# Rotated queries and keys by swapping rows with transfers, and experts behind step 5 of the last batch

## The diff under test

Ahead of the live batches, at b = -2, all four products stay. For every later batch only q and k are made (in steps 7 and 11, half A); VectorE multiplies each by cos and by a sin table that now carries the signs, and four transfers per matrix (turn_pairs) swap blocks of 32 partitions of the product with sin, which GpSimd then adds. For that the order of the head dimensions over the partitions changes. GpSimd splits q in step 8 and k in step 12, where it did both in step 12. Row sends: two a step in the last two batches, fewer in the second halves of the two batches before. The experts come behind step 5 of the last batch, where they came behind step 3; result loads and combinations follow by two steps and one.

```diff
 USES = [
...
-    (4, "A", "out", -1), (4, "B", "v1", 2), (5, "A", "maxT", 2), (6, "A", "ctxT", 0), (9, "A", "maxT", 3),
-    (10, "A", "ctxT", 1), (10, "B", "q", 2), (11, "A", "qrot", 2), (11, "B", "k", 2), (12, "A", "krot", 2),
+    (4, "A", "out", -1), (4, "B", "v1", 2), (5, "A", "maxT", 2), (6, "A", "ctxT", 0), (7, "A", "q", 2), (8, "A", "qrot", 2), (9, "A", "maxT", 3),
+    (10, "A", "ctxT", 1), (11, "A", "k", 2), (12, "A", "krot", 2),
...
-        if (_b, _s) > (ROUTE + 1, ROUTED_AT - STEPS) and (_s < 12 or _b >= B - 2):
-            _m = min((2, 2, 2, 1)[_s % NT], 2 * TILES - _n)
+        if (_b, _s) > (ROUTE + 1, ROUTED_AT - STEPS):
+            _m = min(2 if _b >= B - 2 else ((2, 2, 2, 1) if _s < 8 else (0, 0, 1, 1))[_s % NT], 2 * TILES - _n)
...
-EXPERTS_AT = 3
+EXPERTS_AT = 5
...
+    if kind in ("qrot", "krot"):
+        return b == -2
...
+            def turn_pairs(qk, b):
+
+                wait(sp, misc_emptied, use_no(b - 2, "qk"[qk], 2, 0) + 1)
+                sp.wait_ge((q_split, k_split)[qk], b)
+                for i in range(4):
+                    to, of = 32 * i, 32 * (i ^ 1)
+                    sp.dma_start(rest[to:to + 32, qk, :], rope_b[of:of + 32, qk, :]).then_inc(
+                        (q_turned, k_turned)[qk], 16)
...
+                if (b, s) == (-1, 3) or s == 7 and 0 <= b < B - 2:
+                    turn_pairs(0, b + 2)
+                if (b, s) == (-1, 3) or s == 11 and 0 <= b < B - 2:
+                    turn_pairs(1, b + 2)
                 if s == 7 and 0 <= b + 1 < E:
                     load_expert(b + 1, d)
...
-                    dst = (rope_a if kind in "qk" else rope_b)[:, 0 if kind[0] == "q" else 1, :]
-                    nc.vector.tensor_tensor(dst, bank(b, kind), (cos_sb if kind in "qk" else sin_sb)[:],
-                                            ALU.mult).then_inc(misc_emptied, 1)
...
+                    nc.vector.tensor_tensor(rope_a[:, qk, :], filled, cos_sb[:], ALU.mult)
+                    nc.vector.tensor_tensor(rope_b[:, qk, :], filled, sin_sb[:], ALU.mult).then_inc(misc_emptied, 1)
...
-                i = STEPS * (b - B + 1) + s - 2 * NT
+                i = STEPS * (b - B + 1) + s - 2 * NT - 1
...
+            def split_at(b):
+                return (9, 10) if b < 0 else (8, 12)
...
-                if s == (12 if b >= 0 else 9) and 1 <= b + 2 < B:
...
+                if s in split_at(b) and 1 <= b + 2 < B:
+
+                    base, qk = seq_at[("s", b, s)], split_at(b).index(s)
...
+                    a, r = rope_a[:, qk, :], rest[:, qk, :]
+                    wait(pool, (q_turned, k_turned)[qk], at(4 * 16 * (b + 2), 4 * 16, d))
+                    link(nc.gpsimd.tensor_tensor(a, a, r, ALU.add), base, 1, d)
...
-    cos_t, sin_t = (np.tile(np.repeat(f(angle), 2 * PAIRS, axis=0), (2, 1)).astype(np.float32)
+    cos_t, sin_t = (np.tile(np.repeat(f(angle), PAIRS, axis=0), (4, 1)).astype(np.float32)
                     for f in (np.cos, np.sin))
+    sin_t.reshape(2, 2, HALF // 2, L)[:, 1] *= -1
...
-        return lay(np.asarray(w).reshape(PAIRS, 2, HD, D), 3, 1, 2, 0).reshape(D, D)
+        return lay(np.asarray(w).reshape(PAIRS, 2, HD // 2, 2, D), 4, 1, 3, 2, 0).reshape(D, D)
```

More of the change, by code:

```diff
@@ L237, in block_kernel @@
         rows_kept = sem("rows_kept")
+        q_turned, k_turned = sem("q_turned"), sem("k_turned")
         late_made, late_turned, late_copied, late_logits, logits_kept = (
@@ L528, in step @@
                 if (b, s) == (-1, 8):
-                    pe.wait_ge(misc_emptied, ORDER[(b, "krot", 2)] + 1)
+                    pe.wait_ge(misc_emptied, ORDER[(b, "k", 2)] + 1)
                     late_rows()
@@ L841, in rotated_weights @@
                 for src, dst in ((wqT, wqr), (wkT, wkr)):
-                    s2, d2 = (a[:].rearrange("p (n two h) -> p n two h", two=2, h=PAIRS) for a in (src, dst))
-                    nc.vector.tensor_scalar(d2[:, :, 0, :], s2[:, :, 1, :], -1.0, None, ALU.mult)
-                    last = nc.vector.tensor_copy(d2[:, :, 1, :], s2[:, :, 0, :])
+                    s2, d2 = (a[:].rearrange("p (hh two m) -> p hh two m", hh=2, two=2) for a in (src, dst))
+                    for two in (0, 1):
+                        last = nc.vector.tensor_scalar(d2[:, :, two, :], s2[:, :, 1 - two, :], -1.0, None, ALU.mult)
                 last.then_inc(rot_made, 1)
@@ L901, in shared @@
                 else:
-                    if kind == "q" and b + rel >= 1:
-                        dve.wait_ge(k_split, at(b + rel, 1, d))
-                    dst = (rope_a if kind in "qk" else rope_b)[:, 0 if kind[0] == "q" else 1, :]
-                    nc.vector.tensor_tensor(dst, bank(b, kind), (cos_sb if kind in "qk" else sin_sb)[:],
-                                            ALU.mult).then_inc(misc_emptied, 1)
-                    if b == -2 and kind in ("qrot", "krot"):
-                        dve.wait_ge(misc_emptied, ORDER[(-2, kind, 2)] + 1)
-                        split(0 if kind == "qrot" else 1)
+                    if kind in "qk" and b + rel >= 1:
+                        dve.wait_ge((q_split, k_split)["qk".index(kind)], at(b + rel, 1, d))
+                    qk, filled = "qk".index(kind[0]), bank(b, kind)
+                    if b == -2:
+                        dst, table = (rope_a, cos_sb) if kind in "qk" else (rope_b, sin_sb)
+                        nc.vector.tensor_tensor(dst[:, qk, :], filled, table[:], ALU.mult).then_inc(misc_emptied, 1)
+                        if kind in ("qrot", "krot"):
+                            dve.wait_ge(misc_emptied, ORDER[(-2, kind, 2)] + 1)
+                            split(qk)
+                        return
+                    nc.vector.tensor_tensor(rope_a[:, qk, :], filled, cos_sb[:], ALU.mult)
+                    nc.vector.tensor_tensor(rope_b[:, qk, :], filled, sin_sb[:], ALU.mult).then_inc(misc_emptied, 1)
             def step(b, s, d):
@@ L1159, in _ @@
                         tot += M_LINKS
-                    if (bb, ss) == (-1, 9) or ss == 12 and 2 <= bb + 2 < B:
-                        seq_at[("s", bb)] = tot
-                        tot += 2 * S_LINKS
+                    if ss in split_at(bb) and 1 <= bb + 2 < B:
+                        seq_at[("s", bb, ss)] = tot
+                        tot += S_LINKS
             PER = GROUPS * M_LINKS + 2 * S_LINKS
@@ L1186, in step @@
                 if s == 1 and 0 <= b + 1 < B:
-                    wait(pool, misc_emptied, use_no(b - 1, "krot" if b <= 0 else "v1", 2, d) + 1)
+                    wait(pool, misc_emptied, use_no(b - 1, {-1: "krot", 0: "k"}.get(b, "v1"), 2, d) + 1)
                     if b >= 1:
@@ L1203, in step @@
                     send(SENDS[(b, s)])
-                if s == (12 if b >= 0 else 9) and 1 <= b + 2 < B:
[L1206 to L1218, removed]
+                if s in split_at(b) and 1 <= b + 2 < B:
+                    base, qk = seq_at[("s", b, s)], split_at(b).index(s)
+                    wait(pool, (q_written, k_written)[qk], at(2 * len(RUNS) * 16 * (b + 2), 2 * len(RUNS) * 16, d))
+                    wait(pool, misc_emptied, use_no(b, "k" if b == -1 else "qk"[qk], 2, d) + 1)
+                    a, r = rope_a[:, qk, :], rest[:, qk, :]
+                    wait(pool, (q_turned, k_turned)[qk], at(4 * 16 * (b + 2), 4 * 16, d))
+                    link(nc.gpsimd.tensor_tensor(a, a, r, ALU.add), base, 1, d)
+                    link(nc.gpsimd.tensor_copy(parts[:, qk, 0, :], a), base, 2, d)
+                    link(nc.gpsimd.tensor_tensor(r, a, parts[:, qk, 0, :], ALU.subtract), base, 3, d)
+                    link(nc.gpsimd.tensor_copy(parts[:, qk, 1, :], r), base, 4, d)
+                    nc.gpsimd.tensor_tensor(parts[:, qk, 2, :], r, parts[:, qk, 1, :], ALU.subtract).then_inc(
+                        (q_split, k_split)[qk], 1)
                 if (b, s) == (-2, 12):
```

## The program it belongs to

```python
xn = _layernorm(x, axis=-1)
# attention, per batch
q, k, v = (proj(W_Q), proj(W_K), proj(W_V))
q = q * cos + _rotate_half(q) * sin        # _rotate_half: (x1, x2) of each pair becomes (-x2, x1)
k = k * cos + _rotate_half(k) * sin
scores = jnp.einsum('bhqd,bhkd->bhqk', q, k) / math.sqrt(HEAD_DIM)
attn = jax.nn.softmax(scores, axis=-1)
ctx = jnp.einsum('bhqk,bhkd->bhqd', attn, v)
attention = jnp.einsum('bld,ed->ble', ctx, W_O)
# experts, per token
scores = jax.nn.softmax(xt @ Wg.T, axis=-1)
w, idx = jax.lax.top_k(scores, TOPK)
h = jax.nn.silu(jnp.einsum('td,ehd->teh', xt, W1)) * jnp.einsum('td,ehd->teh', xt, W3)
out = jnp.einsum('teh,edh->ted', h, W2)
y = jnp.einsum('te,ted->td', cw, out)
x = x + attention + y
```

## Where the time went without the edit

| what | value |
|---|---|
| time, median of 3 executions | 635.11 us (634.07 to 640.25) |
| the profiled execution | 635.89 us, span 634.1 us |
| PE busy | 565.1 us (89%) |
| DVE busy | 481.9 us (76%) |
| ACT busy | 412.8 us (65%) |
| POOL busy | 250.5 us (40%) |
| maxima on VectorE (L920), 256 of them | 1222 ns each |
| one of a batch's four normalisation parts (L860) | 0.34 us |
| chain that ended last | PE 62%, ACT 12%, DVE 12%, DMA 5%, issue 5% |

### Profiler output for the unedited kernel

The page is one execution under the profiler, slowest core; times in us unless marked ns, Lnnn a source line. Parts: engine busy times, 40 slices in busy tenths (PEclk is TensorE's granted clock), DMA queues, the critical chain, the costliest instruction groups (busy, mean ns, idle before and its releaser), DMA issues.

```text
span 634.1 us, 14469 instructions
## 1 busy us (share of the span) xinstructions
PE 565.1 (89%) x4959; PEld 297.3 (47%) x4960; DVE 481.9 (76%) x878; ACT 412.8 (65%) x774; POOL 250.5 (40%) x399
## 2 busy tenths in 40 slices
PE   4436999999999998989999999897999999999885
PEld 2213233332333332223233323234999999999522
DVE  6978798888889879999987998796444545444684
ACT  2101786786877877567677778687666656666694
POOL 4260104312501700521586676754344444444320
PEclk9855799999999999999999999899999999999999
DMA  6577051474356376036137217412222222221482
GB/s 189 139 155 139 1 87 29 124 126 64 101 101 111 77 128 112 1 102 124 47 79 170 79 44 164 115 36 57 56 64 62 62 63 64 65 62 51 131 223 68
DMA packets 63788, 58.21 MB, mean 92 GB/s; under 512 B 7036, under 2 KB 59772, under 8 KB 62188
## 3 DMA queue, kind: packets, MB, share of 16 engines
q1 hardware_dynamic: 59416, 48.63, 35.7%
q0 software_dynamic: 4320, 8.89, 4.6%
HBM read 28.78 MB, written 28.32 MB: 90 GB/s over the span
## 4 chain that ended last, share of the span: by engine, by line
PE 62%; ACT 12%; DVE 12%; DMA 5%; issue 5%; SPq 2%; POOL 1%; ACTq 0%; DVEq 0%
PE ps L631 15%; PE ps L579 12%; PE ps L544 12%; ACT probs L711 10%; PE ps L643 8%; DVE negm L920 6%; PE ps L495 4%; PE ps L467 2%; PE ps L557 2%; DMA q_st<-mrow 2%; DMA k_st<-terms 2%; ACT ctx_sb L751 1%; PE ps L491 1%; PE ps L626 1%; PE ps L462 1%
## 5 line engine op out<-in xcount | busy, mean ns | idle before, releaser
L711 ACT ACTIVATE probs<-ps 128x512 f32<-128x512 f32 x512 | 279.8, 598 | 100.1 <-PE ps L544 95.7
L920 DVE TENSOR_REDUCE negm<-ps 128x2 f32<-128x1024 f32 x256 | 309.1, 1222 | 43.2 <-PE ps L557 36.2
L557 PE MATMUL ps<-k_st,q_st 48*128 48x512 bf16 x512 | 171.4, 404 | 10.2 <-DVE negm L920 10.2
L544 PE MATMUL ps<-q_st,k_st 51*128 51x512 bf16 x512 | 171.2, 390 | 8.6 <-DMA q_st<-mrow 3.3
L579 PE MATMUL ps<-probs,v_st 128*32 128x256 f32 x2048 | 165.4, 395 | 9.9 <-ACT ctx_sb L751 4.7
L631 PE MATMUL ps<-xn,probs 128*118 128x128 f32 x852 | 106.4, 275 | 0.0
L1261 POOL DMA_INDIRECT results<-v_stage,y_to x71 | 68.0, 957 | 88.7 <-DVE v_stage L1092 86.4
L544 PEld LDWEIGHTS ps<-q_st,k_st 51*128 51x128 bf16 x512 | 39.4, 93 | 131.4 <-ACT probs L711 94.4
L631 PEld LDWEIGHTS ps<-xn,probs 128*118 128x118 f32 x852 | 100.0, 184 | 0.0
L1099 DVE TENSOR_TENSOR parts<-rest,ps 118x384 f32<-118x384 f32 x71 | 39.4, 555 | 77.0 <-PE ps L631 69.2
L1181 POOL CAST msplit<-negm 128x16 bf16<-128x16 f32 x32 | 6.9, 214 | 201.2 <-DVE negm L920 201.2
(11 more groups left out here) (148 smaller groups left out, 465.2 us busy)
## 6 DMA issues: line engine op xcount, KB each, us to landing
terms<-parts SPq DMA_DIRECT2D x32, 192.0 KB
q_st<-terms SPq DMA_DIRECT2D x16, 384.0 KB
k_st<-terms SPq DMA_DIRECT2D x16, 384.0 KB
slots<-blank SPq DMA_DIRECT2D x12, 387.0 KB, 7.4
xt<-slots SPq DMA_DIRECT2D x71, 64.5 KB, 1.8
terms<-parts SPq DMA_DIRECT2D x32, 128.0 KB
w_sb<-in_w SPq DMA_DIRECT2D x16, 176.0 KB
x_sb<-in_x SPq DMA_DIRECT2D x8, 256.0 KB, 4.9
```

Of the source, the lines that this page charges most:

```text
L544: nc.tensor.matmul(score_bank(b, s, j), k_st[par][own, h // 2, kb * P:(kb + 1) * P], q_st[par][own, h // 2, :], start=True, stop=True).the ...
L557: last = nc.tensor.matmul(ps_m[:, 2 * half + hh, :], q_st[mb][own, 2 * mg + pr, qb * P:(qb + 1) * P], k_st[mb][own, 2 * mg + pr, :], start ...
L711: nc.scalar.activation(probs[:, n % 8, :], score_bank(b, s, j), ACT.Exp, scale=float(HD) ** -0.5).then_inc(probs_made, 1)
L920: nc.vector.tensor_reduce(negm[:, g % 2, qb, 2 * pr:2 * pr + 2], ps_m[:, 2 * half:2 * half + 2, :], axis=AX.X, op=ALU.max, negate=True).th ...
```

## Timing with the edit

Change in run time: +2.7%.

The changed kernel takes 653.14 us (652.44 to 653.80, 4 executions) against 634.59 us before: 1.027 times as long, 95% interval 1.023 to 1.031. It is slower by 18.6 us; 629 was forecast, with 621 to 636 as the range. The kernel before was run again beside each group of experiments, with medians of 634.30 and 635.22 us, and each experiment is compared with the one beside it.

The account below looks back on a forecast made before the run. The prediction took TensorE to set the pace in the attention batches. Its terms summed as 635.1 - 12.2 + 4 + 1 + 2 - 1 = 628.9 us, given as 629 us with a range of 621 to 636.

Parts of the forecast that it names:

- TensorE sets the pace, and each removed product gives 0.93 us: Quiet attention batch: TensorE busy 49.00 of 51.10 us; removing two of four query and key products saves 0.93 us each.
- Two multiplications in one half step on VectorE take back 0.7 us a batch: Half step with both multiplications beside a reduction: VectorE 2.60 us against TensorE's 2.16; charged 4 us in all.
- Six batches gain: Six live batches still prepare a later one: 6 x 2 x 0.93 = 11.2 us saved at most.
- The lead-in gains about 1 us: Stretch ahead of the first live batch: perhaps 1 us saved on top of the 11.2 us.
- The swaps and the expert weights hold the mask rows of step 9 by 0.2 us a batch: SyncE's queue: transfers, then expert weights, stand ahead of step 9's maxima, wanted in step 12; charged 1 us in all.
- The row sends cost nothing and the last ends in time: GpSimd before the experts: the split fits its idle time, the last row send no longer ends late; no charge.
- The wait at the entry of the experts grows by about 2 us: Step 5's mask rows go out on SyncE's queue, 3.01 us, ahead of the first tile; 2.46 us wait grows 2.
- Moving the experts leaves the number of steps alone, and about 1 us comes back behind them: Experts start two steps later, same step count; result loads no longer delay step 8's mask rows, giving about 1 us.
- The strongest way to slower, mask rows late behind swaps and weights in every batch: Step 9's mask rows held 3 us or more past step 12, every batch: 639 us; slower by over 1%: 0.09.

## Looking back

### Why the prediction was wrong

The main cause of the slowdown is the later experts with the new row sends, 12.6 us. The second is the transfers that rotate batch 1 in the lead-in, 9.3 us, the largest single step. The new rotation of the later batches gave 3.1 us back. Added one after the other to the kernel before (634.30 us), the parts of the change measured so: the new rotation for batches 2 to 7 alone, 631.25 us, 3.1 less; batch 1 rotated by transfers too, 640.57, 9.3 more; the experts behind step 5 too, 648.20, 7.6 more; the new sends too, 653.14, 4.9 more. Experts and sends together, put alone into the kernel before with its old rotation, cost 17.2 us (651.46). The executions of one kernel lie up to 8 us apart, so the steps are rough. The two halves together make 18.6 us and not 17.2 + 6.3, since the new sends are thinner in batches 4 and 5: with the new rotation these two batches then take 100.0 us and not 105.6, with the old one 102.2 and not 102.8.

- **TensorE sets the pace, and each removed product gives 0.93 us.** Right where TensorE does set the pace: three quiet batches became 5.0 us shorter (153.8 to 148.8 us), 1.65 each of the 1.86 forecast.
- **Two multiplications in one half step on VectorE take back 0.7 us a batch.** Too large. In a quiet batch 0.2 us of the 1.86 are missing, for all causes together.
- **Six batches gain.** Wrong. In the batch that chooses the experts VectorE is busy 46.5 of 48 us before and 46.6 after, and nothing was gained there. Batches 4 and 5 gained 2.8 us together in the changed kernel, but lost 2.8 with the new rotation and the old sends (105.6 us against 102.8). The rotation with no lead-in loss gained 3.1 us in all (631.25 against 634.30).
- **The lead-in gains about 1 us.** This step failed. It counted two products and left out where the swaps stand in SyncE's queue: issued at 30.65 us right behind the first stack loads, they let GpSimd's split start at 40.88 and not at 32.03, everything behind it in the queue moved, and TensorE stood 8.13 us for the mask rows of step 4 (1.1 before) and 13.6 us for the first stacks (11.4 before). The lead-in became 8.9 us longer. With batch 1 rotated in the old way the split started at 32.46 us, and the kernel took 631.25 and not 640.57 us. The Trainium skill, in "DMA: Bandwidth & Descriptors", section "Queues, rings and completion order", says that each DMA engine takes the descriptors of a ring in ring order; the trace fits that, as 64 KB swaps with a median of 2.3 us to landing in the whole run had one of 7.9 behind the stack loads of the lead-in, and one of them took 9.2.
- **The swaps and the expert weights hold the mask rows of step 9 by 0.2 us a batch.** No such wait shows: in the three quiet batches (96 to 245 us) TensorE never stood for mask rows, and these batches took 148.8 or 148.9 us in every kernel with the new rotation.
- **The row sends cost nothing and the last ends in time.** This step failed. Eight sends of 1.26 us and a split fill 11.1 us, longer than the four steps beside them (10.8 us in the kernel before, 416.24 to 427.07). GpSimd's wait for the first 32 sends to land moved from step 1 of batch 6 to step 4 and grew from 2.12 to 8.23 us, behind the stack loads of step 2; TensorE then stood 6.34 us for the maxima's split. With the old sends put back the whole change took 648.2 us, 4.9 less, although batches 4 and 5 then took 5.6 more: in the last two batches the new sends cost 7.4 us.
- **The wait at the entry of the experts grows by about 2 us.** Right in direction: 2.46 became 5.59 us, with the mask rows of step 5 issued from 451.40 us and the first tile right behind them at 454.13. Left out was what the longer wait does to the clock: it was 0.66 in the first 10 us of the experts and not 0.83, and the expert stage took 158.3 us and not 156.8. In the kernel with the new rotation for batches 2 to 7 alone it was 1.00 there, and the stage took 155.3.
- **Moving the experts leaves the number of steps alone, and about 1 us comes back behind them.** This step failed, and it was priced as a gain. With the sends of before, moving the experts from behind step 3 to behind step 5 took the kernel from 640.57 to 648.20 us, 7.6 more. The number of steps is the same, but the way from the stack loads of batch 6 to the first expert tile became 8.6 us longer (48.7 to 57.3), 2.9 of it the longer wait at the entry, while the stretch behind the experts did not shorten: in the whole change it lasted 36.6 us with ten steps as it had 36.5 with twelve. TensorE was busy 3.8 us less in it (25.04 and 28.82) and idle 3.9 us more. The largest single wait there is one of 5.16 us: GpSimd's own combination of results now stood between the result loads and the split for step 9. With that combination one step later, the stretch took 34.7 us and TensorE waited 4.14 us for the mask rows behind the result loads. The 1 us that was to come back could not, since in the kernel before TensorE waited only 0.4 us for mask rows behind the experts. With the sends and batch 1 as before and the combination out of the way, the later experts still cost 7.9 us (639.16 against 631.25).
- **The strongest way to slower, mask rows late behind swaps and weights in every batch.** It named the right object and the wrong place: mask rows were late once in the lead-in, by a queue full of batch 1, and in the three quiet batches TensorE never waited for them. Its 639 us was 14 us short.

How the time behind the experts divides between the steps, the result loads and VectorE's seven combinations was not separated, and neither was why the old sends lengthen batches 4 and 5 once the queries are split earlier.

### What to carry to other kernels

A stage that runs between two steps can be moved only if what ran beside those steps is moved too: count what the steps behind it were hiding (loads, combinations, small transfers in the same queue), not only the steps. And a change that is worth 1.65 us a batch in the steady state must be traced through the first batch, where its transfers meet the start-up loads: the late swap of one batch there cost 9.3 us, more than five such batches gain. Engines that take their work in list order give a late item to everything behind it, so look at what stands between a long wait and the next thing TensorE needs.

### What the runs showed of the hardware

Waits can cost more than their length, since TensorE's granted clock fell behind them. In the kernel after, by window (PEclk is the third number from the end, as a share of 2.4 GHz):

```profile
70.70:83.00 12.30, 11.97 (x66) 3.44 (x67) 7.35 (x6) 7.34 (x14) 0.00 (x0) 0.50 0.01 2
...
412.90:418.00 5.10, 4.49 (x30) 1.23 (x31) 2.10 (x2) 2.62 (x5) 3.96 (x6) 0.55 0.16 50
418.00:424.00 6.00, 5.93 (x60) 1.77 (x62) 5.61 (x7) 4.66 (x9) 4.63 (x8) 1.00 0.16 52
...
624.50:629.30 4.80, 4.72 (x30) 1.75 (x30) 0.00 (x0) 2.62 (x5) 0.00 (x0) 0.52 0.96 229
```

Behind the waits of 6.34 and 5.16 us it stood near 0.5, that is 1.2 GHz, for about 5 us, and eight products with the values took 1.08 us in place of 0.64; behind the wait in the lead-in it was low for 12.3 us (the kernel before was at 0.50 from 55 to 65 us and at 0.62 from 65 to 75). A short wait did not always do it: at the entry of the experts the clock was 0.83 in the first 10 us in the kernel before, with a wait of 2.46 us, and 1.00 with one of 2.6 us in the kernel that has the new rotation for batches 2 to 7 alone. The Trainium skill says in "TensorE: Matmul & The Clock Gate", section "HAM oscillation — how this bites in real kernels", that a wait for data can throttle the engine so that the next stretch starts at the lower clock; these rows agree.

The indirect sends of GpSimd, 0.96 us each and 1.26 us from one to the next, landed within 2.4 us in a quiet stretch (the last one before was issued at 435.93, and SyncE, which waits for it, loaded the first tile at 438.25), but the last of the first 32 was seen 9.2 us after its issue (394.01 to 403.25) when it went out just behind the stack loads.
